# A gated state-space block with eight routed experts: the exponents' rows made on the chip in quarters of the partitions, the late chunks' rows in five transfers, and the late chunks prepared beside expert tiles

**Trace summary.** One profiled execution on the slowest core, in us unless ns is written; L12 is line 12 of the kernel. 1 busy time (PEld: TensorE's weight loads), 2 busy tenths in 40 slices (PEclk: granted clock), 3 DMA queues, 4 the chain that ended last, 5 costly groups with the idle time before them and its releaser, 6 DMA issues.

```text
span 153.4 us, 2998 instructions
## 1 busy us (share of the span) xinstructions
PE 136.8 (89%) x956; PEld 102.4 (67%) x958; DVE 106.9 (70%) x311; ACT 80.1 (52%) x196; POOL 72.7 (47%) x98
## 2 busy tenths in 40 slices
PE   6999998989998995949998999799979999969980
PEld 2349644333237885827996898689868989848860
DVE  0886659995078862724738984958787697897973
ACT  3088473595899864233437444626454646665000
POOL 7977993405702274523455654737371724423000
PEclk9999789999999999996999999999999999999999
DMA  4913004387695079995284846655565550028044
GB/s 120 339 13 40 0 0 191 108 242 201 225 244 113 0 233 270 187 308 204 79 257 156 196 139 208 167 175 177 169 168 176 163 165 37 19 65 230 0 137 137
DMA packets 16983, 23.25 MB, mean 152 GB/s; under 512 B 2232, under 2 KB 8936, under 8 KB 16968
## 3 DMA queue, kind: packets, MB, share of 16 engines
q1 hardware_dynamic: 13016, 17.90, 39.4%
q0 software_dynamic: 1840, 4.12, 9.8%
q10 hardware_dynamic: 2112, 1.05, 2.4%
HBM read 19.13 MB, written 3.64 MB: 148 GB/s over the span
## 4 chain that ended last, share of the span: by engine, by line
PE 66%; DVE 14%; issue 7%; DMA 6%; ACT 3%; another core or an unknown queue 2%; SPq 1%; POOL 0%; DVEq 0%; ACTq 0%; POOLq 0%
PE pair_a L442 10%; PE bank L451 10%; PE bank L339 6%; DMA w_t<-w 6%; PE bank L358 4%; PE pair_b L482 3%; PE pair_a L391 2%; PE bank L352 2%; PE bank L499 2%; PE pair_b L391 2%; PE pair_b L538 2%; DVE L L1131 2%; PE pair_a L428 2%; PE pair_b L428 2%; PE pair_b L430 2%
## 5 line engine op out<-in xcount | busy, mean ns | idle before, releaser
L856 POOL DMA_INDIRECT f_rows<-f_t,tok_out x23 | 23.0, 999 | 39.7 <-ACT f_t L713 37.2
L851 POOL DMA_INDIRECT xg<-xn_rows,tok_in x23 | 23.1, 1003 | 18.0 <-DVE tok_out L1117 6.7
L442 PE MATMUL pair_a<-xgT,w_t 128*128 128x128 f32 x184 | 26.0, 286 | 3.2 <-ACT xgT L702 2.8
L442 PEld LDWEIGHTS pair_a<-xgT,w_t 128*128 128x128 f32 x184 | 23.5, 197 | 8.0 <-issue 5.4
L706 ACT ACTIVATE hT<-pair_a 128x512 f32<-128x512 f32 x23 | 13.7, 597 | 22.9 <-PE pair_a L442 17.9
L451 PE MATMUL bank<-w_t,hT 128*128 128x128 f32 x184 | 25.4, 281 | 0.0
L451 PEld LDWEIGHTS bank<-w_t,hT 128*128 128x128 f32 x184 | 22.4, 191 | 1.9 <-issue 1.9
L1102 DVE SCALAR_TENSOR_TENSOR cv<-bank,half_w,cv 128x384 f32<-128x384 f32 (+3 forms) x30 | 19.3, 643 | 5.9 <-issue 2.7
L1131 DVE TENSOR_TENSOR L<-L,pair_b 128x512 f32<-128x512 f32 x15 | 10.2, 683 | 8.3 <-PE pair_b L471 8.3
L696 ACT ACTIVATE x_w<-x_dt,sm 128x64 f32<-128x64 f32 x60 | 15.8, 343 | 0.0
L702 ACT ACTIVATE xgT<-pair_a 128x128 f32<-128x128 f32 x23 | 6.2, 277 | 12.8 <-PE pair_a L436 12.8
(11 more groups left out here) (207 smaller groups left out, 269.3 us busy)
## 6 DMA issues: line engine op xcount, KB each, us to landing
w_t<-w SPq DMA_DIRECT2D x46, 256.0 KB
late_k<-ec_rows SPq DMA_DIRECT2D x1, 1280.0 KB
xn_rows<-xn POOLq DMA_DIRECT2D x1, 1024.0 KB, 5.4
out<-xn SPq DMA_DIRECT2D x4, 256.0 KB, 2.2
ecum<-ec_rows SPq DMA_DIRECT2D x2, 448.0 KB
xs<-x SPq DMA_DIRECT2D x2, 256.0 KB, 3.8
xs<-x ACTq DMA_DIRECT2D x2, 256.0 KB, 4.3
ecum<-ec_rows SPq DMA_DIRECT2D x2, 256.0 KB
```

The lines of the kernel that those rows point to most:

```text
L442: ins = mm(bank[j % 2][:, h * P:(h + 1) * P], w1_t[:, j % 4, h * P:(h + 1) * P], xgT[:, j % 3, :], start=True, stop=True)
L851: g.indirect_dma_start(xg[:, j % 4, :], None, xn_rows, bass.IndirectOffsetOnAxis(tok_in[:, j:j + 1], 0))\
L856: g.indirect_dma_start(f_rows, bass.IndirectOffsetOnAxis(tok_out[:, j:j + 1], 0), f_t[:, j % 4, :], None)\
```

**Starting point.**

- median of three executions: 156.81 us (155.72 to 157.41)
- the profiled execution: 155.15 us, its span 153.4 us
- mean granted TensorE clock: 0.978 of full speed
- busy: TensorE, VectorE, ScalarE, GpSimd: 136.8, 106.9, 80.1, 72.7 us
- moved by DMA: 23.25 MB, mean 152 GB/s
- chain that ended last: PE 66%, DVE 14%, issue 7%, DMA 6%, ACT 3%

**Computes.**

```python
xn = layernorm(x)
# state-space branch
q = xn * rsqrt(mean(xn * xn) + 1e-6) * norm_w
z, x_ssm, B, C, dt_raw = split(q @ in_proj_w.T)           # 256, 256, 128, 128, 4
xc = silu(causal_conv4(x_ssm) + conv_b)
dt = softplus(dt_raw + dt_bias)                             # one for each head
dA = exp(-exp(A_log) * dt)
h = h * dA[t] + (dt[t] * xc[t]) outer B[t]                  # state of 64 x 128 for each head
y[t] = h @ C[t] + D * xc[t]
s = xn + (y * silu(z)) @ out_proj_w.T
# expert branch
e = argmax(xn @ Wg + bg)
f = gelu(xn @ W1[e]) @ W2[e]                                # hidden 512
out = x + s * silu(f)
```

**Patch.** In the kernel before, VectorE cuts c into three pieces, six small transfers lay them out in rows of seg_l and seg_r, and a seventh spreads the rows of minus ones. Now TensorE writes +c and -c of four chunks at a time directly into eight rows in each quarter of the partitions, sixteen products of 32 rows in all; ScalarE and VectorE cut them into three pieces, told apart by a row's place through the constant columns of ends, and five VectorE operations write seg_l and seg_r for all chunks. The exponents of four chunks are then four products, each of 32 partitions, into four banks, followed by four masks; ScalarE still takes two chunks at a time. The order of the gates, the keys and the convolution's products around them is changed with it. The ecum rows come in three pairs of transfers in place of two, the late_k rows in five transfers, after the weights of tiles 6, 8, 10, 12 and 14, in place of one after those of tile 5. Chunk 3 is prepared from step 0, and chunks 10 to 15 up to one step earlier than before, the last of them ending in step 11.

```diff
 OWN_BANK = 8
-AHEAD = [n + 2 for n in range(10)] + [13, 15] + [None] * 4
-SECOND = {9: 12, 10: 14}
+AHEAD = [2, None, 4, 5, 6, 7, 8, 9, 11, 12, 14] + [None] * 5
+SECOND = {0: 3, 7: 10, 9: 13, 10: 15}
...
 LATE_TOKENS = (NT - LATE) * P
-KEYS_AT = {3: 11, 6: 12, 9: 13, 10: 14, 12: 15}
+KEYS_AT = {3: 11, 6: 12, 8: 13, 9: 14, 10: 15}
+ROWS_AT = (6, 8, 10, 12, 14)
+QUAD = (0, 1, 4, 5)
...
         neg_a = sb("neg_a", [P, NH])
-        decay = sb("decay", [P, 2, NT * NH])
-        cT = sb("cT", [P, P])
-        ecT = sb("ecT", [P, P])
-        pc = sb("pc", [P, 3, P], BF16)
-        rest = sb("rest", [P, 2, P])
-        minus = sb("minus", [R12, NH, P], BF16)
+        decay = sb("decay", [P, NT * NH])
+        decay_h = sb("decay_h", [P, NT * NH])
+        decay_8 = sb("decay_8", [P, NT * NH, 8])
+        ecT = sb("ecT", [NT * NH, P])
+        part = sb("part", [P, 2, NG * P], BF16)
+        less = sb("less", [P, NG * P])
+        ends = sb("ends", [P, 3, 2, NH, 4])
+        end_q = sb("end_q", [P, 3, 2, NH])
+        end_h = sb("end_h", [P, 2, NH])
+        end_s = sb("end_s", [P, 2])
+        later = sb("later", [P, 2])
+        seg_l = sb("seg_l", [P, NG * P], BF16)
+        seg_r = sb("seg_r", [P, NG, NH, P], BF16)
...
         L = sb("L", [P, NT * NH, P])
-        seg_r = L[0:R12 + 3, NT * NH // 2:, :].rearrange("p k t -> p (k t)").bitcast(BF16)
...
             sp.dma_start(wo[:].rearrange("p c d -> p (c d)"), w_out).then_inc(load_wo, 16)
-            sp.wait_ge(minus_ready, 5)
-            sp.dma_start(seg_r[0:R12, :].rearrange("r (n k) -> r n k", n=NT),
-                         bc(minus[:].rearrange("r h t -> r (h t)").unsqueeze(1), [R12, NT, NH * P])).then_inc(minus_in, 16)
-            def pieces(q):
-                sp.dma_start(seg_l[NH * q:NH * (q + 1), :], pc[NT * NH:, q, :]).then_inc(pieces_in, 16)
-            sp.wait_ge(cT_done, 2)
-            pieces(0)
-            sp.wait_ge(pieces_done, 1)
-            pieces(1)
-            sp.wait_ge(pieces_done, 3)
-            pieces(2)
...
             sp.wait_ge(ecT_done, 1)
-            sp.dma_start(ec_rows, ecT[NT * NH:, :]).then_inc(ec_stored, 16)
-            for j in range(2, 4):
-                load_experts(j)
-            sp.wait_ge(ec_stored, 16)
+            sp.dma_start(ec_rows, ecT[:]).then_inc(ec_stored, 16)
             ec_heads = ec_rows.rearrange("(q b n) t -> b q (n t)", q=2, b=2)
-            for n, at in enumerate((slice(0, GP), slice(GP, LATE * P))):
+            def rows_of(n):
+                at = slice(n * GP, min((n + 1) * GP, LATE * P))
...
                                  bc(ec_heads[half, :, at].unsqueeze(0), [HD, 2, at.stop - at.start])).then_inc(ecum_in[n], 16)
-            def late_rows():
-                sp.dma_start(late_k[:], bc(ec_rows.rearrange("(h n) t -> h (n t)", h=NH)[:, LATE * P:].unsqueeze(0),
-                                           [P, NH, LATE_TOKENS])).then_inc(late_in, 16)
+            def late_rows(k):
+                at = slice((LATE + k) * P, (LATE + k + 1) * P)
+                sp.dma_start(late_k[:, :, k * P:(k + 1) * P],
+                             bc(ec_rows.rearrange("(h n) t -> h (n t)", h=NH)[:, at].unsqueeze(0), [P, NH, P])).then_inc(late_in, 16)
+            load_experts(2)
+            sp.wait_ge(ec_stored, 16)
+            rows_of(0)
+            load_experts(3)
+            rows_of(1)
...
                 if j == 5:
-                    late_rows()
+                    rows_of(2)
+                if j in ROWS_AT:
+                    late_rows(ROWS_AT.index(j))
...
                 mm(bank[2], w_bc[:], tokens_T(g * GP, GP), start=True, stop=True).then_inc(v_ps, 1)
+            gates(0)
...
             mm(bank[3][:, 0:D], wT[:, 1, :], wT[:, 0, :], start=True, stop=True).then_inc(w_bc_ps, 1)
-            conv_inputs(0, 1, 7)
-            gates(0)
+            gates(1)
...
                 .then_inc(rank_ps, 1)
-            gates(1)
-            pe.wait_ge(sums_ready, 3)
-            pe.wait_ge(log_decay_done, 2)
-            pe.wait_ge(w_bc_done, 1)
-            mm(bank[3][:, 0:P], decay[:].rearrange("p a k -> p (a k)"), upto[:], start=True, stop=True)
-            mm(bank[3][:, P:P + NT * NH], after[:], decay[:, 0, :], start=True, stop=True)
-            mm(bank[3][:, P + NT * NH:2 * P], ones[:], decay[:, 0, :], start=True, stop=True).then_inc(cum_ps, 1)
...
             gates(2)
+            conv_inputs(0, 0, 6)
+            pe.wait_ge(sums_ready, 3)
+            pe.wait_ge(log_decay_done, 3)
+            pe.wait_ge(w_bc_done, 1)
+            mm(bank[3][0:NT * NH, 0:P], decay_h[:], upto[:], start=True, stop=True)
+            mm(bank[3][:, P:P + NT * NH], after[:], decay[:], start=True, stop=True)
+            mm(bank[3][:, P + NT * NH:2 * P], ones[:], decay[:], start=True, stop=True).then_inc(cum_ps, 1)
             pe.wait_ge(rank_used, 2)
-            read_keys(0)
+            for n in range(NT):
+                q, k = n % 4, n // 4
+                ins = mm(bank[2][32 * q:32 * (q + 1), k * P:(k + 1) * P], decay_8[:, n * NH:(n + 1) * NH, :].rearrange("p h k -> p (h k)"), upto[:],
+                         start=True, stop=True)
+            ins.then_inc(rows_ps, 1)
...
             gates(3)
-            pe.wait_ge(v_done, 1)
-            read_keys(1)
+            conv_inputs(0, 1, 7)
             def log_decays(k):
-                if k >= 2:
-                    pe.wait_ge(L_done, k - 1)
-                for n in (2 * k, 2 * k + 1):
-                    mm(pairs[k % 2][:, n % 2, :], seg_l[:, n * P:(n + 1) * P], seg_r[:, n * NH * P:(n + 1) * NH * P],
-                       start=True, stop=False)
-                    ins = mm(pairs[k % 2][:, n % 2, :], ident_bf[:], never[:].rearrange("p h t -> p (h t)"), start=False, stop=True)
-                ins.then_inc(seg_ps, 1)
+                if k:
+                    pe.wait_ge(L_done, 2 * k)
+                for q in range(4):
+                    at = slice(32 * q, 32 * (q + 1))
+                    mm(bank[QUAD[q]], seg_l[at, k * P:(k + 1) * P], seg_r[at, k, :, :].rearrange("p h t -> p (h t)"), start=True, stop=False)
+                for q in range(4):
+                    ins = mm(bank[QUAD[q]], ident_bf[:], never[:].rearrange("p h t -> p (h t)"), start=False, stop=True)
+                    if q % 2:
+                        ins.then_inc(seg_ps, 1)
...
                     tile(js[2], lambda: None)
+            pe.wait_ge(z_done, 4)
             pe.wait_ge(bf_ready, 5)
-            pe.wait_ge(minus_in, 16)
-            pe.wait_ge(z_done, 4)
-            keep_busy(3, 0)
-            pe.wait_ge(pieces_in, 16 * 3)
-            pe.wait_ge(pieces_r_in, 16 * 3)
+            pe.wait_ge(seg_done, NH + 1)
             log_decays(0)
+            read_keys(0)
...
             log_decays(1)
-            for k in range(2, 4):
-                log_decays(k)
-                pe.wait_ge(v_done, k)
-                read_keys(k)
-            log_decays(4)
-            log_decays(5)
-            for h in range(2):
-                pe.wait_ge(tap, 3 * (h + 1))
-                conv_inputs(1, h, 6 + h)
-                log_decays(6 + h)
+            pe.wait_ge(v_done, 1)
+            read_keys(1)
+            log_decays(2)
+            pe.wait_ge(v_done, 2)
+            read_keys(2)
+            pe.wait_ge(tap, 3)
+            conv_inputs(1, 0, 6)
+            log_decays(3)
+            pe.wait_ge(v_done, 3)
+            read_keys(3)
+            pe.wait_ge(tap, 6)
+            conv_inputs(1, 1, 7)
...
                 a(vT[:, g * GP:(g + 1) * GP], bank[2], ACT.Copy).then_inc(v_done, 1)
-            act.wait_ge(small_const, 2)
-            last_tap(0, 0)
-            last_tap(0, 1)
...
             gates(2)
-            keys_to_sbuf(0)
+            act.wait_ge(small_const, 2)
+            last_tap(0, 0)
+            act.wait_ge(rows_ps, 1)
+            a(part[:, 0, :], bank[2], ACT.Copy).then_inc(part_done, 1)
+            act.wait_ge(less_done, 1)
+            a(part[:, 1, :], less[:], ACT.Copy).then_inc(part_done, 1)
+            last_tap(0, 1)
...
             act.wait_ge(cum_ps, 1)
-            act.wait_ge(cT_done, 2)
+            a(ecT[:], bank[3][0:NT * NH, 0:P], ACT.Exp).then_inc(ecT_done, 1)
             a(sm[:, 9:11, :].rearrange("p a b -> p (a b)"), bank[3][:, P:2 * P], ACT.Exp).then_inc(cum_exp, 1)
-            a(ecT[:], cT[:], ACT.Exp).then_inc(ecT_done, 1)
-            keys_to_sbuf(1)
...
                 a(th[:, h, 0:size], cv[:, h, at:at + size], ACT.Tanh).then_inc(th_done, 1)
-            for k in range(4):
-                decay_matrices(k)
-                if k in (1, 2):
-                    keys_to_sbuf(k + 1)
-            decay_matrices(4)
+            decay_matrices(0)
+            decay_matrices(1)
+            keys_to_sbuf(0)
+            decay_matrices(2)
+            decay_matrices(3)
+            keys_to_sbuf(1)
...
             conv_tanh(0, 0)
+            decay_matrices(4)
             decay_matrices(5)
+            keys_to_sbuf(2)
...
```

(92 more changed lines are left out.)

**Forecast.** It took TensorE as nearly gapless in the preparation, weights' waits as stalling the first tiles, VectorE as pacing the tail; +2.0 - 3.5 - 1.7 = -3.2 us, from 156.8 to about 153.6 us, range 150.2 to 157.8 us.

**After the run.** The edit cost 3.7% of the run time.

| | before | changed |
|---|---|---|
| median of ten executions | 156.63 us (154.15 to 158.38) | 164.36 us (159.82 to 167.93) |
| ratio to the kernel before | | 1.0374, 95% interval 1.0214 to 1.0533 |
| the profiled execution, its span | 155.15 us, 153.4 us | 162.41 us, 160.7 us |
| mean granted TensorE clock | 0.978 | 0.958 |

The change made the kernel slower, by 3.7% in the ratio. From the page of the changed kernel: the shares of the chain that ended last (before, 66% TensorE and 6% DMA), and one of the costliest groups of TensorE.

A forecast was written before the change was run, and what follows sets the result against it.

The forecast's parts named there:

- the preparation: About 26 to 47 us: the new exponents' rows are a longer round trip; 2 us of loss.
- five transfers of 256 KB: First tiles, 57 to 70 us: late rows sent in fifths over ten tiles remove most TensorE idling; 3.5 us gained.
- the tail: VectorE sets the pace from 127.6 to 137.8 us; moving its work to steps TensorE limits gains 1.7 us.
- The early stall: First tiles, 57 to 70 us: TensorE idled 1.74 and then 2.16 us, with late rows queued ahead of experts' weights.
- case for the other side: 32-row products do not overlap, preparation grows 3.8 us more, smaller packets still delay weights by half: about 159 us.
- The four 32-row products: In the preparation: they may run side by side, products and masks taking 6.4 us in place of 10.2 us.
- the first exponent product: In the preparation, at 31.92 us before: it was to come about 1.4 us later.
- What the prediction took to be absorbed: In the preparation: the one-hot comparison, from 28.53 us, comes about 4.5 us later, mostly absorbed by idle time behind it.

**Why the prediction was wrong.**

The prediction was 153.6 us, 3.2 us below the kernel before, as the sum of a loss of 2 us in the preparation, a gain of 3.5 us from sending the late chunks' rows in five transfers of 256 KB, and a gain of 1.7 us in the tail. Measured: 164.36 us against 156.63 us.

**The main cause is the five transfers, by the length of their runs.** Each one takes, for every partition, four runs of 512 bytes from four places: in all 2,560 short packets in place of 512 packets of 2,560 bytes. While such packets are under way the DMA engines are nearly full and move little (from 80 to 84 us a share of 0.96 at 65 GB/s), and the experts' weights of tiles 11, 13 and 15, issued behind them, held TensorE until 9.6 to 12.1 us after their issue. TensorE waited 8.7 us for weights, 0.4 us before. With the transfers at the same places and of the same size, but in one run of 2,048 bytes for each partition, the kernel took 155.14 us (154.3 to 159.09) and TensorE did not wait for weights, where the changed kernel took 165.62 us (161.28 to 166.69) on the same chip. With one transfer of 1,280 KB again it took 157.33 us (155.26 to 161.28). Sent from ScalarE's queue, so that no weights stood behind them, the short runs gave 169.02 us, with 11.4 us of waits for weights: what is held up is the 16 engines and not one queue. The Trainium skill says the same in "DMA: Bandwidth & Descriptors", section "Issuing engines are not separate DMA queues": the transfers of all engines run on the same 16 DMA engines and interleave. The trace of that kernel agrees, by its 11.4 us. The long-run kernel also reads from a second copy of the rows, laid out by chunk; whether the short length alone or also the four separate source rows, read by all 128 partitions, makes them slow was not tried.

**The step that failed** is the one that took the late transfers for a matter of bytes in one place: "Five transfers of a fifth each, spread over ten tiles, should remove most of this." It put 3.5 us of gain on them and nothing for weights held up later. The early stall did shrink: from tile 4 to tile 8 the changed kernel took 15.4 us (58.46 to 73.87 us), the kernel before 17.9 us (59.17 to 77.08 us), 2.5 us gained and not 3.5. Part of the 3.5 us was never the transfer's: of the two waits that the prediction added up, 1.74 and 2.16 us, the first is one for ScalarE, and it stayed, at 2.03 us, and at 1.59 us with the five transfers as the only change. Then, over the tiles that follow the second to fifth transfers, the changed kernel fell from 3.2 us ahead at tile 8 to 4.7 us behind at tile 15 (108.36 against 103.63 us): 7.9 us lost where none was in the sum. The prediction named the smaller packets only in its case for the other side, where they would halve the gain, about 1.75 us, and never as a loss. No row of the trace before showed such packets beside a stall of the loop, so the price was assumed rather than read.

**Without the short runs** the forecast gain does not come either. The kernel with long runs, which has all the rest of the change, took 155.14 us against 156.49 us, ratio 0.9952 with an interval from 0.989 to 1.0014; 3.2 us was forecast. The two other terms of the sum were wrong as well.

**The preparation** was forecast to lose 2 us, but the loop's first hidden product came 1.7 us earlier (45.67 against 47.39 us). The four 32-row products do run side by side, all four in 0.4 us (the two pairs start at 35.24 and 35.25 us and take 0.39 us, as one product did before), the sixteen small products took 1.08 us, and the first exponent product started 0.9 us earlier where 1.4 us later was forecast. What the prediction took to be absorbed was not: the one-hot comparison came 2.9 us later, and with it the first gather (38.42 against 35.51 us), for which TensorE then waited 0.87 us. With only this part of the change the kernel took 156.34 us against 155.73 us, four and seven executions, no difference that can be told: there the gathers start behind 1.4 MB of ecum rows, and the first transpose waits 4.08 us. A start of the loop that comes earlier is worth only what its first transfers allow.

**The tail** was forecast to gain 1.7 us by moving work of VectorE from the last steps to steps 7 to 10, but the work costs time there too. In the kernel with long runs, which is free of the stall, tile 15 to tile 21 took 23.7 us (102.28 to 125.97) against 21.6 us before (103.63 to 125.27), and from tile 21 to the end of the span 27.6 against 28.1 us: 0.5 us gained and 2.1 us lost. VectorE's added work in steps 7 to 10 makes TensorE wait there; its busy time from 120 to 124 us, first column after the length, is 4.00 us before and 2.84 us in the kernel with long runs, while VectorE's, the third, goes from 2.65 to 3.54 us. The two stretches, before and with long runs:

```profile
120.00:124.00 4.00, 4.00 (x39) 3.71 (x38) 2.65 (x9) 2.42 (x8) 2.16 (x3) 1.00 0.63 174
```

```profile
120.00:124.00 4.00, 2.84 (x24) 2.53 (x26) 3.54 (x10) 1.66 (x5) 0.99 (x1) 1.00 0.60 176
```

With the old transfers in both, the kernel took 156.82 us with the earlier preparation and 156.34 us without: no gain that four executions can tell. The mistake was to take steps 7 to 10 as limited by TensorE with room on VectorE. The chain of the kernel before already ran through VectorE from 108.93 to 113.83 us, in step 7, with pieces such as these:

```profile
109.58 0.63 DVE cv L1102
...
111.19 0.53 DVE r_y L1145 x2
...
113.06 0.77 DVE state L1179 x4
```

**Left open.** How much the five transfers cost with how much of the change around them was not settled. By the medians it is 2.9 us in the kernel before (158.6 against 155.73 us), 4.8 us in the kernel with new rows and old preparation (161.09 against 156.34 us, where the ecum rows' order differs too), and 8.3 us with both (165.62 against 157.33 us). By the fastest execution of each it is 4.1 (156.23 against 152.17), 6.1 (160.47 against 154.42) and 6.0 us (161.28 against 155.26). So a cost that grows from the second to the third is not shown, and with four executions of most of these kernels the first difference is uncertain as well.

**What to carry to other kernels.**

Before a large transfer is cut into parts, work out the contiguous run that each part leaves for a partition: here the cut took runs from 2,560 to 512 bytes and cost more than the stall it removed. A second copy laid out in the order of the parts took that loss back, and no more (ratio to the kernel before 0.9952). Price a transfer beside a stream that is needed soon by the number of its packets, and look for its effect on the stream's landing, in every queue. Before a wait is counted as gain, see what it waits for. Work moved from a tail to an earlier step is a gain only if the engine that does it, in its own order, is ahead there.

**What the runs showed of the hardware.**

- Packets of short rows that every partition reads were far dearer than their bytes. From 81 to 84 us of the changed kernel the packets of SyncE's queue, most of them short, filled the engines:

```profile
DMA packets 251, 0.21 MB, mean 70 GB/s; under 512 B 11, under 2 KB 194, under 8 KB 251
...
q1 hardware_dynamic: 251, 0.21, 100.1%
```

That is 3 us x 16 / 251 = 0.19 us for a packet of some 840 bytes on average (183 packets lie between 512 bytes and 2 KB, 57 above). The Trainium skill, "DMA: Bandwidth & Descriptors", section "Specifications", gives 512 bytes as the least transfer for line rate. This trace does not agree for rows of 512 bytes that all 128 partitions read: it moved 70 GB/s, and the kernel with runs of 2,048 bytes 223 GB/s on average from 74 to 94 us, the changed kernel 182.
- The DMA engines were mostly idle for 8 us while a transfer was still out. Tile 15's weights, issued by 96.24 us, held TensorE until 108.36 us, though the engines' share was 0.34 from 96 to 100 us and 0.42 from 100 to 104 us; only from 104 to 108 us was it 0.87. What the transfer waited for in that time the trace doesn't tell.

```profile
96.00:100.00 4.00, 2.36 (x21) 2.36 (x22) 1.55 (x7) 0.76 (x3) 1.86 (x2) 1.00 0.34 119
100.00:104.00 4.00, 4.00 (x38) 3.58 (x36) 2.57 (x7) 2.16 (x10) 1.96 (x2) 1.00 0.42 90
```

- After TensorE had stood 4.08 us for tile 15's weights, its granted clock from 108 to 112 us was 0.50, 1.2 GHz of 2.4, and eight hidden products took 2.07 us in place of 1.16 us, the eight that follow them on the chain 1.71 us in place of 1.10 us: this stall for weights cost 1.5 us more than its own length.
